# Cross-attention pipeline of a Perceiver block: each batch's weighted sum of values moved ahead of the next keys, and one exponential moved ahead of a key copy

**Trace summary.** One profiled execution on the slowest core, in us unless ns is written; L12 is line 12 of the kernel. 1 busy time (PEld: TensorE's weight loads), 2 busy tenths in 40 slices (PEclk: granted clock), 3 DMA queues, 4 the chain that ended last, 5 costly groups with the idle time before them and its releaser, 6 DMA issues.

```text
span 79.5 us, 1962 instructions; the slowest of 8 cores (77.9 to 79.5 us)
## 1 busy us (share of the span) xinstructions
PE 72.1 (91%) x787; PEld 47.1 (59%) x787; DVE 42.0 (53%) x144; ACT 29.2 (37%) x80; POOL 15.1 (19%) x28
## 2 busy tenths in 40 slices
PE   4998995999999999998699978999999999999950
PEld 1325834969986978786495576755624353566520
DVE  1047689469069379764689686366732203023050
ACT  0601660960965937820107755001073351202000
POOL 2053089600029000500317600021000000000000
PEclk9999999999999999999999985559999999999999
DMA  0988999999999999999999999999999997000001
GB/s 6 160 218 271 279 359 298 293 324 364 317 359 354 317 321 305 334 330 359 326 359 321 338 330 342 334 313 350 379 342 293 367 317 272 16 8 0 0 0 66
DMA packets 4192, 21.15 MB, mean 266 GB/s; under 512 B 468, under 2 KB 984, under 8 KB 2008
## 3 DMA queue, kind: packets, MB, share of 16 engines
q1 hardware_dynamic: 3744, 20.43, 78.4%
q10 hardware_dynamic: 440, 0.61, 2.7%
HBM read 20.90 MB, written 0.13 MB: 265 GB/s over the span
## 4 chain that ended last, share of the span: by engine, by line
PE 70%; DVE 12%; DMA 10%; issue 2%; SPq 2%; ACT 1%; DVEq 0%
DMA ctxT<-in_ctx 10%; PE kvb L365 8%; PE scores L365 6%; PE scores L360 5%; PE tb L452 5%; PE scores L653 5%; PE scores L672 5%; PE kvb L672 4%; PE obk L365 3%; PE tb L618 3%; PE kvb L653 2%; PE obk L653 2%; DVE ctxL L922 2%; PE obk L470 2%; DVE ctxH L920 2%
## 5 line engine op out<-in xcount | busy, mean ns | idle before, releaser
L718 ACT ACTIVATE probs<-scored,nmax 128x257 f32<-128x257 f32 x16 | 7.9, 500 | 0.6 <-DVE nmax L932 0.6
L360 PE MATMUL obk<-zeros 128*128 128x512 bf16 x11 | 4.9, 632 | 1.2 <-DVE zeros L902 1.2
L932 DVE CUSTOM_DVE_ANT_0 scored<-scores,mask_all 128x257 f32<-128x257 f32 x16 | 5.8, 420 | 0.0
L360 PE MATMUL scores<-zeros 128*128 128x512 bf16 x15 | 4.5, 436 | 0.2 <-DVE total L896 0.2
L452 PE MATMUL tb<-cst,probs 128*128 128x128 f32 x32 | 4.5, 278 | 0.1
L840 POOL TENSOR_TENSOR ctxL<-ctxT,ctxH 128x516 fp32r<-128x516 f32 x2 | 2.6, 1286 | 8.1 <-ACT ctxH L758 8.0
L943 DVE COPY v<-kvb 128x512 f32<-128x512 f32 x3 | 2.1, 692 | 3.7 <-PE kvb L365 3.7
L725 ACT ACTIVATE pT<-tb 128x512 f32<-128x512 f32 x5 | 3.0, 598 | 2.8 <-PE tb L452 2.6
L452 PEld LDWEIGHTS tb<-cst,probs 128*128 128x128 f32 x32 | 3.5, 141 | 0.6 <-issue 0.3
L709 ACT ACTIVATE kT<-kvb,cst 128x258 f32<-128x258 f32 x4 | 1.9, 478 | 5.3 <-PE kvb L365 5.3
L653 PE MATMUL scores<-w,xin 128*32 128x512 f32 x32 | 3.8, 598 | 0.0
(11 more groups left out here) (225 smaller groups left out, 162.3 us busy)
## 6 DMA issues: line engine op xcount, KB each, us to landing
w<-in_w SPq DMA_DIRECT2D x16, 1024.0 KB, 22.8
late<-in_late SPq DMA_DIRECT2D x1, 1544.0 KB, 12.7
ctxT<-in_ctx SPq DMA_DIRECT2D x3, 258.0 KB, 8.5
ctxT<-in_ctx ACTq DMA_DIRECT2D x1, 258.0 KB, 6.6
wq<-in_wq SPq DMA_DIRECT2D x1, 256.0 KB, 4.3
wk<-in_wk SPq DMA_DIRECT2D x1, 256.0 KB, 6.6
wv<-in_wv ACTq DMA_DIRECT2D x1, 256.0 KB, 8.1
bo<-in_bo SPq DMA_DIRECT2D x1, 256.0 KB, 13.2
```

Source lines behind the costliest of these rows:

```text
L360: mm(bank[:], zeros[:, 0:P], zeros[:], start=True, stop=True)
L718: A(probs[:, h, r % 2, 0:KEYS], scored[:, i % RING], ACT.Exp, bias=nmax[:, i:i + 1], scale=-1.0, accum_out=rsum[:, b, r:r + 1]).then_inc(a ...
L932: dve.tensor_tensor_reduce(scored[:, i % RING], sbk[r][:, 0:KEYS], mask_all[:, b, 0:KEYS], -1.0, 3e38, ALU.add, ALU.min, accum_out=nmax[:, ...
```

**Timings so far.**

| what | value |
|---|---|
| time before, median of 3 (lowest to highest) | 82.64 us (82.52 to 82.69) |
| the profiled execution's own time | 81.35 us |
| its span on the slowest cores (3 and 6) | 79.5 us |
| spans of the eight cores | 77.9 to 79.5 us |
| TensorE busy | 72.1 us (91%) |
| VectorE, ScalarE, GpSimd busy | 42.0, 29.2, 15.1 us |
| chain that ended last, TensorE's share | 70% |
| batch pipeline on core 3 | about 10.5 to 35 us |
| ScalarE's copy of batch 1's second pT half, core 3 | 23.82 to 24.42 us |

**Computes.**

```python
# x: (32, 32, 256), ctx: (32, 257, 256), 16 heads of 16, all float32
q = layernorm(x) @ Wq.T + bq
k = ctx @ Wk.T + bk
v = ctx @ Wv.T + bv
att = einsum('bhqd,bhkd->bhqk', q, k) / sqrt(16)
att = where(mask == 0, -inf, att)
out = einsum('bhqk,bhkd->bhqd', softmax(att, axis=-1), v)
x = x + out @ Wo.T + bo
# then: x = x + self_attention(layernorm(x)); x = x + expert_choice_ffn(layernorm(x))
```

**Change tried.** TensorE issues the attend of batch b-1 directly behind the scores of batch b, ahead of the keys of batch b+1 and the values of batch b. The wait for the copied last values moves from the first attend to the second, because the first now comes ahead of the matmuls that make them. On ScalarE the first exponential of each batch comes ahead of the copy of the next batch's first key half. No operation is added or taken out.

```diff
@@ attend(b), TensorE
                 pe.wait_ge(*dve_v(f"v{b}"))
-                if b == 0:
+                if b == 1:
                     pe.wait_ge(*dve_i("vlast"))
@@ the batches, TensorE
             for b in range(B):
                 if b:
                     scores(b)
+                    attend(b - 1)
                 else:
                     first_scores()
...
                 values(b)
-                if b:
-                    attend(b - 1)
                 turn_probs(b, 0)
                 turn_probs(b, 1)
@@ the batches, ScalarE
             for b in range(B):
+                exps(b, 0)
                 if b < B - 1:
                     keys(b + 1, 0)
-                exps(b, 0)
                 exps(b, 1)
                 exps(b, 2)
                 exps(b, 3)
```

**Forecast.** TensorE was taken as the bound. The gap gain of about 0.2 us and the short waits cancel; attend 1's 1.05 us wait less that gap gives 0.8 us: 82.64 + 0.8 = 83.4 us, range 82.4 to 83.8 us.

**After the run.** The kernel now needs 1.3% more time.

| | before | after |
|---|---|---|
| median of 20 runs (lowest to highest) | 82.06 us (80.44 to 85.17) | 82.54 us (81.47 to 85.46) |
| ratio of the undisturbed runs, 95% interval | | 1.0127 [1.0073, 1.0182] |
| span of the slowest core, profiled execution | 79.5 us | 80.0 us |
| spans of the eight cores | 77.9 to 79.5 us | 78.6 to 80.0 us |

The change makes the kernel 1.3% slower, about 1.0 us (82.06 x 0.0127). The difference of the two medians is smaller because both sets hold runs disturbed by a lower clock on one die; the ratio leaves these out.

What follows compares the result with a forecast made beforehand.

Steps and rivals of the forecast that it cites:

- the end of the pipeline: Behind the last attend: the last exponential was to set the pace as before, with no loss.
- the collision: GpSimd's low context part, starting at 23.45 us against 23.47, holds VectorE's first rep_p to about 24.8 us; net loss 0.8 us.
- The wait on a losing core: Attend 1 waits about 1.05 us behind the scores, with pT ready near 25.45 us instead of 24.07.
- the filled gap: TensorE's 0.16 us idle before batch 3's second key half, filled by the attend; about 0.2 us gained with the slower start.
- the short waits: Each of three attends, directly behind the scores, waits some 0.05 to 0.1 us for pT.
- the stated way to the other side: rep_p goes ahead of GpSimd on every core, gap and waits nearly cancel, and the time is 82.6 us.

**Why the prediction was right, and where it was not.**

**The main cause.** TensorE sets the pace here, and the weighted sum (attend), moved up directly behind the next scores, makes it wait for others in two places. The times below are of one stretch, from TensorE's low key part of batch 1 to its transposes of the second norm. First, on every core the end of the pipeline comes 0.46 us later (24.58 to 25.04 us on core 2): the last batch's exponentials are 0.25 us late, and its values, made behind an attend, hold back the reciprocal and the product rep_r that the last expand needs. Second, on the cores where GpSimd's low context part gets ahead of VectorE's small product rep_p (the losing cores; on the winning ones rep_p goes first), rep_p takes 1.34 us instead of 0.21. The turned probabilities pT are copied behind it, the attend waits 1.35 us for them, and the core loses 1.1 us more (26.13 us on core 6). The metric is the slowest of eight cores, and it rose by 1.3% [0.7%, 1.8%], about 1.0 us.

**How much each part makes.** With rep_p forced to go first the kernel took 82.24 us, with GpSimd forced to go first 82.92 us, and the kernel before 81.94 us, all on one chip. By these times the forced collision is 0.68 us of the 0.98 us lost there; by the stretches of undisturbed cores it is 0.35 to 0.5 us (25.31 to 25.42 us and 25.77 to 25.82 us) of about 1.2. The two do not agree, and the forced kernels differ from the changed one: in the first GpSimd starts about 0.36 us later than there and holds VectorE's second small product for 0.99 us instead of 0.70, and in the second it starts 0.36 us earlier. That the collision costs is shown; its share of the 1.0 us is not. In the changed kernel it varies with which cores lose, and with their other delays: in a second execution of it a losing core spanned 80.3 us and a winning one 80.2 us.

**The direction was right, and the size near.** The forecast was 83.4 us over 82.64 us, a ratio of 1.009, and the measured ratio is 1.0127; 0.58 of the chance had been put on slower. The time itself, 82.54 us, lies near the lower end of 82.4 to 83.8 us, since the kernel before took 82.06 us over 20 runs and not the 82.64 us of three from which the forecast started.

**The collision was foreseen as it came.** The prediction took GpSimd's start to move by an attend less an exponential, and rep_p's by an attend, which left them 0.02 us apart with GpSimd first. After the change they are 0.00 to 0.02 us apart, and two of eight cores lose in each of two profiled executions. In the trace of core 6 rep_p ended 0.09 us after GpSimd's product (23.56 and 23.47 us), and on core 2, where rep_p went first, it kept its 0.21 us and GpSimd's product took 1.36 us instead of 1.27. In the Trainium skill, the page "SBUF — State Buffer", section "SBUF: two separate sides", calls the port pair of VectorE and GpSimd "an exclusive lock, not a bandwidth split". It says that a VectorE operation with two SBUF inputs and a GpSimd operation that reads SBUF contend for it, and that whichever starts first has it for the whole instruction. With the holding for the whole instruction the trace agrees, by the 0.09 us. Who started first the recorded starts do not tell: GpSimd's is 0.02 us ahead on core 6, which lost, and on core 3, which won.

**The wait on a losing core was sized too small, and the loss there too.** The prediction had the attend wait 1.05 us and the core lose 0.8 us. On core 6 pT was ready 1.09 us behind the end of the scores (24.16 and 23.07 us), close to the forecast, but the attend began only 0.26 us after that, a step that the sum left out. The wait was 1.35 us, and the stretch rose by about 1.5 us over the 24.6 us of an undisturbed core before (26.13 us). That the overall time still came near the forecast is in part luck: only a quarter of the cores lost, and the slowest core of the kernel before is not an average one.

**The step that failed: that the filled gap and the short waits cancel, and that the end of the pipeline is paced as before.** The prediction let TensorE win about 0.2 us by filling an idle before batch 3's keys, let three attends wait 0.05 to 0.1 us each for pT, and took the rest of the pipeline as it was. Up to the scores of batch 3 the two terms do cancel (15.74 us into the stretch before, 15.69 after). The short waits were 0.16, 0.22 and 0.16 us, longer than forecast. On core 2 pT was ready 0.02 us behind the scores, as forecast, and the attend began 0.14 to 0.21 us after that. The last of the three waits has nothing left to cancel against. Behind it, two things come later that the prediction took as fixed. VectorE's copy of batch 2's values now comes directly ahead of the pT copy, so maxima and exponentials of batch 3 are 0.25 us late. And batch 3's values are made behind an attend, so the reciprocal is 0.75 us late, and GpSimd's rep_r and the expand follow it. A core on which rep_p wins therefore loses 0.46 us and not nothing; the attend moved alone, with no collision ahead of pT, took 82.47 us against 81.94. So the stated way to the other side, 82.6 us if all cores win, left this loss out: with all cores winning by force the stretch was 25.31 to 25.42 us, 0.7 to 0.8 above before, though the time, 82.24 us against 81.94, shows less of it. Putting only the last attend back took 0.21 us out of that stretch (25.10 to 25.21 us) and brought the time to 82.01 us. That is the part of the late rep_r; the part of the late exponentials is read from the rows and was tried by no run.

**What the prediction left out: the first exponential ahead of the key copy.** It counted this exchange only as 0.49 us of an earlier GpSimd start. It also puts a maximum on the path to the next values, through the exponential and the key copy. Alone, it shortened the stretch by 0.15 us on three cores (24.42 to 24.45 us) and lengthened it by 0.8 to 0.9 us on two that lost the same race (25.40 and 25.49 us); its time, 81.92 us beside a scattered 82.37 us, settles nothing.

**What to carry to other kernels.**

When a consumer, here the attend, is moved up in an engine's order, read from the trace what its operand waits for at that instant, and what each other engine will do earlier or later because of it; here the work kept its length, and the readiness of pT and of the last values decided. Where two engines that can block each other come within a few hundredths of a microsecond, treat it as a race that some core loses (two of eight here, in each of two executions): the metric of the slowest core can then pay for it. Letting GpSimd wait for the small product made every core win, but held the second small product longer, and the stretch was 0.3 us above that of the cores that won by themselves. Ordering the small product behind the copy that TensorE waits for was not tried. And check the end of the pipeline, where nothing follows to absorb a delay.

**What was not expected of the hardware.**

- The recorded starts do not tell who wins. GpSimd's row began 0.02 us before rep_p on core 6 (22.20 and 22.22, lost), and 0.02 us before it on core 3 as well (22.49 and 22.51), where rep_p still took 0.21 us and the stretch was 25.10 us. On winning cores GpSimd's row was 1.36 to 1.37 us, otherwise 1.27 to 1.30: a GpSimd that came second shows it only in a row that is 0.09 us longer.
- The collision also costs where nothing waits for rep_p directly: with the exponential alone exchanged, TensorE waited 0.69 us for a maximum behind the held rep_p.
- A gap of TensorE that no wait explains came and went among cores of the same kernel. It was 0.46 us in the last expand of core 6 before, 0.77 us there on core 7 with the exponential alone exchanged, and 0.34 us within an attend on core 5 with rep_p always first. Its cause was not looked into.
